# Products with the adjacency's high half first, those with its low half last

### Which function is being tuned?

```python
def gnn(X, A_hat, w, W_agg):                       # X = layernorm(x)
    agg = relu((A_hat @ X) @ W_agg)
    s = sigmoid(w)[:, None]
    return s * agg + (1.0 - s) * X

x = x + gnn(layernorm(x), adj, w, W_agg)
H = gelu(layernorm(x) @ W1 + b1, approximate=False)
probs = softmax(H @ Wg + bg)                       # 8 experts, each row goes to its argmax
x = x + probs[:, e] * (H @ Wd[e] + bd[e])          # e = argmax(probs)
```

### Which lines change?

The wait for `a_lo`, which stood ahead of a chunk's six products, is split in two. The chunk waits for `a_hi` (ScalarE's part) and issues the four products that read `a_hi`, for both halves of the chunk; then it waits for `a_lo` and issues the two products that read it. The number of products, their shapes and the bank that they accumulate in stay; `adj_mm` still counts up after the last product of the chunk.

```diff
             def products(t):
 
                 B, c = divmod(t, CHUNKS)
-                pe.wait_ge(adj_lo, t - CHUNKS + 1)
                 if c == 0 and B >= 2:
                     pe.wait_ge(agg_out, B - 1)
+
+                pe.wait_ge(adj_hi, t - CHUNKS + 1)
                 for q in range(JB):
                     j = c * JB + q
-                    for n, (wt, a) in enumerate(((xw_hi, a_hi), (xw_hi, a_lo), (xw_lo, a_hi))):
-                        mm = nc.tensor.matmul(agg[B % 2][:], wt[:, j, :], a[:, t % RING, q, :],
-                                              start=(j == 0 and n == 0), stop=(j == TILES - 1 and n == 2))
+                    for wt in (xw_hi, xw_lo):
+                        nc.tensor.matmul(agg[B % 2][:], wt[:, j, :], a_hi[:, t % RING, q, :],
+                                         start=(j == 0 and wt is xw_hi), stop=False)
+                pe.wait_ge(adj_lo, t - CHUNKS + 1)
+                for q in range(JB):
+                    j = c * JB + q
+                    mm = nc.tensor.matmul(agg[B % 2][:], xw_hi[:, j, :], a_lo[:, t % RING, q, :],
+                                          start=False, stop=(j == TILES - 1))
                 mm.then_inc(adj_mm, 1)
```

### Where does the old version spend its time?

How to read it: one execution, slowest core, us unless ns; L and a number is a source line. 1 busy time by engine, 2 the same in 40 slices (tenths; PEclk the granted TensorE clock), 3 DMA queues, 4 the chain that set the end, 5 groups by cost and what they waited for, 6 DMA issues and landing times.

```text
span 1000.4 us, 14385 instructions
## 1 busy us (share of the span) xinstructions
PE 960.1 (96%) x4548; PEld 739.3 (74%) x4548; DVE 772.6 (77%) x1380; ACT 672.4 (67%) x846; POOL 279.0 (28%) x269
## 2 busy tenths in 40 slices
PE   7998999999999999999999999999999999998996
PEld 2446777777777777777777777776778777777996
DVE  5748788888888888979797979798968888465443
ACT  1237877777777777787878787876776777543442
POOL 7951012111212121212030302121122312056555
PEclk9999999999999999999999999999999999999999
DMA  9999989999989998999999999999997999344520
GB/s 349 363 353 378 358 310 366 317 368 314 365 315 359 327 352 315 371 317 349 337 346 346 338 348 332 357 328 315 323 358 267 324 323 374 113 122 146 149 64 27
DMA packets 97452, 304.68 MB, mean 305 GB/s; under 512 B 13410, under 2 KB 23906, under 8 KB 97378
## 3 DMA queue, kind: packets, MB, share of 16 engines
q1 hardware_dynamic: 89712, 287.54, 80.4%
q0 software_dynamic: 6224, 15.94, 4.2%
q10 hardware_dynamic: 1442, 0.28, 0.1%
HBM read 289.65 MB, written 14.52 MB: 304 GB/s over the span
## 4 chain that ended last, share of the span: by engine, by line
PE 63%; DVE 24%; ACT 4%; issue 4%; DMA 3%; ACTq 1%; DVEq 0%; SPq 0%; POOL 0%; POOLq 0%
PE agg L822 39%; DVE a_lo L593 15%; PE hb L857 9%; PE yb L936 5%; PE agg L837 5%; ACT a_hi L502 3%; DMA raw<-in_adj 2%; PE hb L892 2%; ACT rec L552 2%; DVE rec L742 1%; DVE st L731 1%; PE tb L870 1%; PE tb L847 1%; DVE rec L727 1%; DMA rows_i<-in_rowid 1%
## 5 line engine op out<-in xcount | busy, mean ns | idle before, releaser
L593 DVE TENSOR_TENSOR a_lo<-raw,a_hi 128x1024 fp32r<-128x1024 f32 x480 | 573.2, 1220 | 120.9 <-ACT a_hi L502 115.2
L502 ACT ACTIVATE a_hi<-raw 128x1024 fp32r<-128x1024 f32 x480 | 503.4, 1060 | 154.3 <-PE agg L822 81.4
L822 PE MATMUL agg<-a_hi,xw_hi 128*128 128x512 f32 x960 | 391.2, 407 | 17.8 <-DVE a_lo L593 15.8
L822 PE MATMUL agg<-a_hi,xw_lo 128*128 128x512 f32 x960 | 377.6, 393 | 0.0
L822 PE MATMUL agg<-a_lo,xw_hi 128*128 128x512 f32 x960 | 374.9, 390 | 0.0
L822 PEld LDWEIGHTS agg<-a_hi,xw_hi 128*128 128x128 f32 x960 | 180.5, 188 | 89.3 <-DVE a_lo L593 53.2
L822 PEld LDWEIGHTS agg<-a_hi,xw_lo 128*128 128x128 f32 x960 | 180.3, 188 | 41.4
L822 PEld LDWEIGHTS agg<-a_lo,xw_hi 128*128 128x128 f32 x960 | 180.7, 188 | 34.0
L476 POOL DMA_INDIRECT records<-rec,pos_b x64 | 101.7, 1590 | 229.2 <-DVE pos_b L782 214.6
L462 POOL TENSOR_TENSOR veps<-mv,eps 128x4 f32<-128x4 f32 x16 | 16.4, 1026 | 425.6 <-DVE mv L736 425.6
L585 ACT ACTIVATE eh<-hb,b1c 128x512 f32<-128x512 f32 x72 | 48.5, 686 | 58.0 <-PE hb L857 35.3
(11 more groups left out here) (140 smaller groups left out, 708.1 us busy)
## 6 DMA issues: line engine op xcount, KB each, us to landing
raw<-in_adj SPq DMA_DIRECT2D x512, 512.0 KB, 5.4
raw<-records SPq DMA_DIRECT2D x43, 132.0 KB, 2.1
xb<-in_x SPq DMA_DIRECT2D x22, 256.0 KB, 5.5
recs<-records SPq DMA_DIRECT2D x28, 132.0 KB, 2.3
recs<-in_x SPq DMA_DIRECT2D x10, 256.0 KB, 6.1
wd<-in_Wd POOLq DMA_DIRECT2D x4, 512.0 KB, 12.3
records<-zrec SPq DMA_DIRECT2D x8, 132.0 KB, 1.7
records<-rec,pos_b POOLq DMA_INDIRECT x64
```

Source lines behind the costliest of these rows:

```text
L502: nc.scalar.activation(a_hi[:, t % RING], raw[:, t % RAW], ACT.Copy).then_inc(adj_hi, 1)
L593: nc.vector.tensor_tensor(a_lo[:, t % RING], raw[:, t % RAW], a_hi[:, t % RING].bitcast(F32), ALU.subtract).then_inc(adj_lo, 1)
L822: mm = nc.tensor.matmul(agg[B % 2][:], wt[:, j, :], a[:, t % RING, q, :], start=(j == 0 and n == 0), stop=(j == TILES - 1 and n == 2))
```

### How fast was the old version?

| | |
|---|---|
| median of 3 runs | 1002.18 us (1001.98 to 1005.54) |
| the profiled execution | 1002.21 us, span 1000.4 us |
| granted TensorE clock, mean | 0.995 |
| busy: TensorE matmul, VectorE, ScalarE, GpSimd | 960.1 (96%), 772.6 (77%), 672.4 (67%), 279.0 us (28%) |
| HBM read | 289.65 MB |

### What happened to the run time?

The kernel now needs 0.94% less time.

| | before | after |
|---|---|---|
| median, 8 runs each | 1003.16 us (1001.86 to 1005.54) | 993.32 us (992.11 to 998.8) |
| ratio | | 0.9906, 95% interval 0.9886 to 0.9926 |
| span of the profiled execution | 1000.4 us | 991.0 us |
| first to last split product | 796.5 us | 786.6 us |

The change makes the kernel 0.9% faster. The products of the 480 split chunks run from 68.5 to 865.0 us in the trace before and from 68.9 to 855.5 us after; the tail behind them is 135 us in both. So all of the gain, 9.9 us in these two traces, lies between the first and the last split product.

A forecast was written before the change was run, and what follows sets the result against it. TensorE was taken to bound the kernel from 68 to 865 us, losing time to late a_lo. About 15 stretches at up to 0.92 us, some 13 us off about 1001 us, gave 989 us, range 980 to 999.

The forecast's parts named there:

- That `a_lo` stops TensorE, and that the time is there to be had: TensorE's weight loads wait 53.2 us for VectorE's a_lo in 90 waits; about 31 us estimated as really lost.
- That the credit of 0.92 us is given once for each stretch in which VectorE is behind: Split chunks: four products between the a_hi and a_lo waits recover at most 0.92 us per stretch of VectorE lag.
- That the two stalls of 0.52 and 0.41 us at ticks 13 and 14 would both shrink to hundredths: Two neighbouring chunks near 505.92 us before the change: their stalls, together 0.93 us, would shrink to some hundredths.
- About 15 stretches, some 13 us, 989 us: About 15 blocks with one stretch each, at most 0.92 us recovered in each: some 13 us, giving 989 us.
- The way to no gain, the DMA at 0.94 busy as the real pace: DMA and raw's refill after a_lo set the pace; TensorE waits later, about 1001 us; within 0.5% given 0.21.

### Why was the prediction right, and where its sum was too large?

The main cause: TensorE no longer waits for the subtraction that makes `a_lo` before a chunk's first product, but before its fifth, and so stands 4 products, 4 x 0.229 = 0.92 us (its credit), further on when VectorE, late with each block's normalisation and routing, hands over the last late `a_lo` of the block. With the new order but the wait left ahead of all six products the kernel took 1003.67 us, as before (ratio 1.0004, 0.9993 to 1.0016); with the wait ahead of the third product an undisturbed block took 51.2 us, between 51.66 before and 50.76 with the change. An undisturbed block gets shorter by exactly the products that stand ahead of the wait: 0, 2 or 4 of them, 0, 0.46 or 0.91 us.

Point by point:

- **That `a_lo` stops TensorE, and that the time is there to be had.** Right. Of the first products of chunks, some 50 came more than 0.15 us late for `a_lo` in the trace before, 26 us in all where about 31 had been estimated from the waits.
- **That the credit of 0.92 us is given once for each stretch in which VectorE is behind.** Right; of the 15 blocks six gained 0.88 to 0.92 us, and two longer ones (12 and 14) 0.94. From block 2 on all but block 4 were 0.90 to 0.95 us ahead of before by the end of tick 14; what is missing in a block was lost behind that. Block 12 shows the limit: VectorE is behind in it from tick 7 to tick 24 without a break, and its three further stalls, at ticks 22 to 24, lose 2.4 us both before and after. With the wait ahead of the third product, which is half the credit, the stalls at ticks 13 and 14 stayed whole, 0.52 and 0.40 us, and only a third, at tick 7, went.
- **That the two stalls of 0.52 and 0.41 us at ticks 13 and 14 would both shrink to hundredths.** Wrong in part. The second stayed whole, 0.62 us between two products instead of 0.23. The first left 0.11 us. A third stall, 0.30 us at tick 7 of the same block, belongs to the same lag and had not been seen: 0.30 + 0.52 + 0.41 us and some 0.1 us of slow restart after each are more than the credit. This didn't change the sum, since that rested on the credit and not on the stalls.
- **About 15 stretches, some 13 us, 989 us.** The mechanism held and the size was off: 9.9 us in the traces, 993.3 us. The sum took the most that a block can gain, and took it in every block: 15 x 0.92 is 13.8; the missing 3.9 us lie in six blocks. In block 4 an addition on GpSimd took 3.35 us instead of 1.08, and VectorE waited for what follows from it: 1.3 us lost. The same happened in block 3 of the kernel with the new order alone (53.0 instead of 51.65 us), so it isn't of the change's making. In block 6 the gate layer waited 0.54 us for the last GELU, which stood on ScalarE behind loads that came late. In blocks 13 and 15, which lack 1.3 us together, the transposes of the expert part waited for their records from DRAM, 0.50 and 0.66 us longer than before. That wait differs between executions: in block 15 it cost 1.5 us before and 0.2 with the new order alone. In blocks 5 and 11 the products were 233 ns apart from about tick 17 to 28: 0.37 us each; what spaces them is open.
- **The way to no gain, the DMA at 0.94 busy as the real pace.** It wasn't. With half of the adjacency left unloaded the DMA was busy 0.57 of the time from 250 to 400 us, and the change still took 10.5 us from the blocks (51.66 to 50.75 us in an undisturbed one). Only in blocks 13 and 15 did the loads cost more than that: halving them took 1.6 or 1.7 us from each without the change and 2.0 and 2.2 us with it. The loads themselves waited for VectorE to give `raw` buffers back, before and then after:

```profile
SPq L351 <- DVE a_lo L593: 592.0, 465, 2.9
...
SPq L351 <- DVE a_lo L593: 582.2, 464, 2.9
```

VectorE is why the stall at tick 14 remains: it is busy nearly without a break there, before and after. One window of each kernel around ticks 7 to 14 of the ninth block, before and then after (us; PE, PEld, DVE, ACT, POOL busy):

```profile
498.00:509.00 11.00, 10.40 (x44) 7.68 (x43) 10.79 (x20) 7.31 (x9) 3.27 (x3) 1.00 0.91 319
```

```profile
494.00:505.00 11.00, 10.77 (x49) 8.28 (x48) 10.79 (x21) 7.72 (x9) 2.62 (x3) 1.00 0.93 325
```

VectorE has 10.79 of 11 us in both. The change doesn't make VectorE quicker; it lets TensorE, 10.40 and then 10.77 us busy, do what doesn't need it first.

The records' wait, from the waits before and then after, and the gate layer's in block 6 after:

```profile
PE tb L847 <- DMA recs<-records: 1.4, 1, 1.4
...
PE tb L853 <- DMA recs<-records: 2.4, 2, 2.0
...
PE hb L898 <- ACT tmp L565: 0.5, 1, 0.5
```

More credit isn't free: with the `a_lo` products moved behind the next chunk's four, a credit of ten products, the wait for `a_lo` fell to 6.5 us, but the kernel took 1016.0 us, since ring slots and finished blocks came free later and TensorE waited for ScalarE instead (its weight loads 15.1 us at the gate layer). 17.8 us of the loss against the change lie in the last three blocks, where waits for records and a lower granted clock (0.95 in two of them) come in too; their shares are open.

### What carries over to other kernels?

Where a consumer waits for several inputs of one step, let it wait for each only ahead of the work that reads it, and put the work on the early input first; the gain is the work moved ahead of the late wait, once for each stretch in which the late producer is behind, and not once for each stall. Sum all stalls of a stretch before saying which of them will go. Move the wait only as far as nothing else is handed over later for it: here four products ahead of the wait gained 9.9 us, and ten, which held back buffers and results, made the kernel 13 us slower than before.

### What did the runs show of the hardware?

**A GpSimd instruction of 128 x 4 elements took as long as VectorE's subtractions beside it.** The timeline after, in block 4 and in block 5:

```profile
237.11 3.47 DVE L593 TENSOR_TENSOR a_lo<-raw,a_hi 128x1024 fp32r<-128x1024 f32 x3
237.28 3.35 POOL L462 TENSOR_TENSOR veps<-mv,eps 128x4 f32<-128x4 f32 x1 [23.99 <-DVE mv L736]
240.71 1.05 POOL L464 TENSOR_TENSOR rstd<-veps,expo 128x4 f32<-128x4 f32 x1
```

```profile
289.18 3.46 DVE L593 TENSOR_TENSOR a_lo<-raw,a_hi 128x1024 fp32r<-128x1024 f32 x3
289.35 1.08 POOL L462 TENSOR_TENSOR veps<-mv,eps 128x4 f32<-128x4 f32 x1 [24.16 <-DVE mv L736]
```

The addition is 0.19 us long at its shortest (last block, no subtractions left). Behind one subtraction it takes 1.08 us and ends with it; in block 4 it ended only with the last of three that followed each other, at 240.63 us. VectorE then stood idle 1.22 us for the result. The Trainium skill, "SBUF — State Buffer", section "SBUF: two separate sides", says that of a VectorE instruction with two SBUF inputs and a GpSimd instruction that reads SBUF the one that starts first has the shared pair of ports for its whole instruction, and the other waits. The trace of block 5 agrees, 1.08 us behind one subtraction of 1.2; in block 4 the addition waited for two more, and why the turn passed in one block and not in the other is open.

**A product after a wait costs another 0.1 us.** After a stall the second product follows the first by 0.34 us instead of 0.23 (508.83 to 509.17 us in the run with the order alone). The Trainium skill, "TensorE: Matmul & The Clock Gate", section "Step-by-step: what each phase is for", says that the next weights are loaded while a matmul runs. The trace fits: at a stall the weight load that is usually done ahead waits too, and the next one starts 0.11 us behind the first product (508.94 us) instead of along with it (509.17 us).

**TensorE's clock during the preparation differs between executions.** From 15 to 25 us of the change with full loads, and of the change with halved loads (the third column from the end is the granted clock):

```profile
15.00:25.00 10.00, 6.17 (x11) 2.46 (x10) 6.90 (x34) 2.55 (x5) 7.13 (x10) 0.83 0.95 359
```

```profile
15.00:25.00 10.00, 6.43 (x15) 2.96 (x16) 7.81 (x37) 2.55 (x5) 7.14 (x10) 1.00 1.03 401
```

In the first, 3.4 of these 10 us were granted 1.2 instead of 2.4 GHz (10.0 - 3.4 / 2 = 8.3, shown as 0.83); in the second none. From 9.5 to 19.5 us, ahead of the fall, TensorE was busy 5.41 us in the first, and 6.10 us in the second. The profiled executions with the full clock there began the split products at 66.2 to 66.4 us, the others at 68.5 to 69.8 us; that the clock is the whole cause isn't shown, as 3.4 us at half speed lose 1.7 us at most. The changed kernel is on both sides, so this difference of 2 to 3.6 us is not the change's, but it is a quarter of its effect or more: gains of this size are better read from the blocks than from two totals.
